# A selective-scan layer with its step sizes spread on GpSimd, its skip factors added on VectorE, and one B-C product in place of two

## What was changed

It acts in both scan layers and nowhere else.

- Softplus takes 6 steps in place of 8: the part lost in 1 + e is e minus ((1 + e) - 1), with no reciprocal.
- GpSimd forms the decays of group 1, and for both groups the step sizes spread over the steps they reach, with both directions summed. VectorE did the decays of group 1 and multiplied sizes with products at 512 elements a partition.
- TensorE forms one B-C product per column, 66 wide, and VectorE reads it twice, shifted by two; before, there were two products of 64. The masked products are summed over both directions once (products_summed), and multiplied into the spread sizes at 256 elements.
- VectorE adds the skip factors onto the diagonal of the sizes times products (skips_added, four instructions for a group), and the diagonals DG and their 16 + 16 matmul instructions are gone. The diagonal's segment sum is zero, so that its exp is one.
- ScalarE takes the exp of group 0's segment sums before the turned copies of both groups, and group 1's after them.

```diff
@@ -49,7 +49,7 @@
...
 LAYERS = 2
 NBC = 2 * DST
-SP_STEPS = 8
+SP_STEPS, SP_ACTS = 6, 2
 NE, R = 4, 16
@@ -172,8 +172,8 @@
...
             return out
         CONV, XS, SZ, DEC, GH, RS = carve((PAIRS - 4) % SLOTS, [(TOK,), (FT, TOK), (FT, TOK), (GROUPS, WAYS, NH, L), (GROUPS, WAYS, NH, L), (GROUPS, GT)])
-        W, DG, GM, XT, YZ, SQ = carve((PAIRS - 3) % SLOTS, [
-            (GROUPS, NH, L), (GROUPS, NH, L), (GROUPS, WAYS, L), (GROUPS, DIN), (GROUPS, FT, GT), (GROUPS, FT, GT)])
+        W, GM, XT, YZ, SQ = carve((PAIRS - 3) % SLOTS, [
+            (GROUPS, NH, L), (GROUPS, WAYS, L), (GROUPS, DIN), (GROUPS, FT, GT), (GROUPS, FT, GT)])
@@ -255,11 +255,11 @@
...
             return [sem(f"{name}{g}") for g in range(GROUPS)]
         dt_filled, x0_filled, bc_filled, z_filled = sem("dt_filled"), sem("x0_filled"), sem("bc_filled"), sem("z_filled")
-        sp_step, sp_exp, sp_ln, ad_made, dec_made = sem("sp_step"), sem("sp_exp"), sem("sp_ln"), sem("ad_made"), sems("dec_made")
+        sp_step, sp_act, ad_made, dec_made = sem("sp_step"), sem("sp_act"), sem("ad_made"), sems("dec_made")
         conv_step, bc_made, x1_made, xs_made, z_made = sem("conv_step"), sem("bc_made"), sem("x1_made"), sem("xs_made"), sem("z_made")
         c_turned, c_placed = sem("c_turned"), sem("c_placed")
-        gs_step, gh_made, x1_filled, xt_filled, seg_filled = sems("gs_step"), sems("gh_made"), sems("x1_filled"), sems("xt_filled"), sems("seg_filled")
-        gm_filled, gm_made, gd_made, dg_made = sem("gm_filled"), sem("gm_made"), sems("gd_made"), sems("dg_made")
+        gf_step, gh_step, x1_filled, xt_filled, seg_filled = sems("gf_step"), sems("gh_step"), sems("x1_filled"), sems("xt_filled"), sems("seg_filled")
+        gm_filled, gm_made, gm_summed, gd_made = sem("gm_filled"), sem("gm_made"), sem("gm_summed"), sems("gd_made")
         xt_made, seg_exp, w_made = sems("xt_made"), sems("seg_exp"), sems("w_made")
         y_filled, yz_made, sq_made, o_filled, ms_filled = sems("y_filled"), sems("yz_made"), sems("sq_made"), sems("o_filled"), sems("ms_filled")
@@ -289,9 +289,16 @@
...
-        def sizes_and_products(g):
-            return DT[:, g, :, :].unsqueeze(3).broadcast_to([P, WAYS, NH, L]), GM[:, g, :, :].unsqueeze(2).broadcast_to([P, WAYS, NH, L])
-
+        GF_STEPS, GH_STEPS = 2, 2
+
+        def sizes_and_reach(g):
+            return DT[:, g, :, :].unsqueeze(3).broadcast_to([P, WAYS, NH, L]), REACH.unsqueeze(2).broadcast_to([P, WAYS, NH, L])
+
+
+        def reaching(g):
+
+            both = GM_PS[g][:, 0:L + 2]
+            return bass.AP(both.tensor, both.offset, [both.ap[0], [2, WAYS], [1, L]])
         def turned(g):
@@ -446,6 +453,25 @@
...
                 pool.tensor_tensor(products[:, 0:n, :], products[:, 0:n, :], products[:, n:2 * n, :], ALU.add).then_inc(wsum_step, 1)
                 n //= 2
+
+            def decays(y, g):
+
+                pool.wait_ge(ad_made, y + 1)
+                wait(pool, seg_filled[g], y)
+                pool.tensor_tensor(DEC[:, g, :, :, :], *decays_and_reach(g), ALU.mult).then_inc(dec_made[g], 1)
+
+            def sizes_by_step(y, g):
+
+                pool.wait_ge(ad_made, y + 1)
+                wait(pool, w_made[g], y)
+                pool.tensor_tensor(GH[:, g, :, :, :], *sizes_and_reach(g), ALU.mult).then_inc(gf_step[g], 1)
+                pool.wait_ge(gf_step[g], GF_STEPS * y + 1)
+                pool.tensor_tensor(GH[:, g, 0, :, :], GH[:, g, 0, :, :], GH[:, g, 1, :, :], ALU.add).then_inc(gf_step[g], 1)
+
+            for y in range(LAYERS):
+                decays(y, 1)
+                for g in range(GROUPS):
+                    sizes_by_step(y, g)
             for t in range(TILES):
@@ -640,32 +666,25 @@
...
             def softplus(y, step):
-                v, m, na, diff, den, r, kept, ln, e, f = (SP[:, n, :] for n in range(10))
+                v, na, e, ln, diff, lost, kept = (SP[:, n, :] for n in range(7))
                 if step == 1:
                     dve.wait_ge(dt_filled, y + 1)
...
                                            small("dtb").unsqueeze(1).broadcast_to([P, GROUPS * WAYS, NH]), ALU.add)
                 elif step == 3:
-                    dve.wait_ge(sp_exp, y + 1)
+                    dve.wait_ge(sp_act, SP_ACTS * y + 1)
                     done = V.tensor_scalar(diff, e, 1.0, 1.0, ALU.add, ALU.subtract)
                 else:
                     dve.wait_ge(sp_step, SP_STEPS * y + step - 1)
                     if step == 2:
-                        V.tensor_scalar(m, v, 0.0, None, ALU.max)
                         done = V.scalar_tensor_tensor(na, v, -1.0, v, ALU.mult, ALU.min)
                     elif step == 4:
-                        V.scalar_tensor_tensor(kept, diff, 0.0, e, ALU.is_equal, ALU.mult)
-                        done = V.scalar_tensor_tensor(den, diff, 0.0, diff, ALU.is_equal, ALU.add)
+                        done = V.tensor_tensor(lost, e, diff, ALU.subtract)
                     elif step == 5:
-                        done = V.reciprocal(r, den)
-                    elif step == 6:
-                        V.tensor_tensor(kept, kept, m, ALU.add)
-                        done = V.tensor_tensor(r, r, e, ALU.mult)
-                    elif step == 7:
-                        dve.wait_ge(sp_ln, y + 1)
-                        done = V.tensor_tensor(f, ln, r, ALU.mult)
+                        done = V.scalar_tensor_tensor(kept, v, 0.0, lost, ALU.max, ALU.add)
                     else:
-                        done = V.tensor_tensor(DT[:, :, :, :].rearrange("p g w h -> p (g w h)"), f, kept, ALU.add)
+                        dve.wait_ge(sp_act, SP_ACTS * (y + 1))
+                        done = V.tensor_tensor(DT[:, :, :, :].rearrange("p g w h -> p (g w h)"), ln, kept, ALU.add)
                 done.then_inc(sp_step, 1)
@@ -694,31 +713,34 @@
...
                 dve.wait_ge(gm_filled, y + 1)
-                V.tensor_tensor(GM[:, g, :, :], GM_PS[g][:, 0:WAYS * L].rearrange("p (w l) -> p w l", l=L), REACH, ALU.mult).then_inc(gm_made, 1)
+                V.tensor_tensor(GM[:, g, :, :], reaching(g), REACH, ALU.mult).then_inc(gm_made, 1)
             def skip_factors(y, g):
...
                 V.tensor_tensor(GD[:, g, :], XT_PS[g][:, P:P + NH], small("drow"), ALU.add).then_inc(gd_made[g], 1)
-            def skip_diagonals(y, g):
+            def skips_added(y, g):
                 dve.wait_ge(gd_made[g], y + 1)
-                V.tensor_tensor(DG[:, g, :, :], GD[:, g, :].unsqueeze(2).broadcast_to([P, NH, L]),
-                                OWN.unsqueeze(1).broadcast_to([P, NH, L]), ALU.mult).then_inc(dg_made[g], 1)
+                dve.wait_ge(gh_step[g], GH_STEPS * y + 1)
+                for h in range(NH):
+                    last = V.scalar_tensor_tensor(GH[:, g, 0, h, :], OWN, GD[:, g, h:h + 1], GH[:, g, 0, h, :], ALU.mult, ALU.add)
+                last.then_inc(gh_step[g], 1)
+
+            def products_summed(y):
+
+                dve.wait_ge(gm_made, GROUPS * (y + 1))
+                V.tensor_tensor(GM[:, :, 0, :], GM[:, :, 0, :], GM[:, :, 1, :], ALU.add).then_inc(gm_summed, 1)
             def scaled_products(y, g):
-
-                dve.wait_ge(gm_made, GROUPS * y + g + 1)
-                V.tensor_tensor(GH[:, g, :, :, :], *sizes_and_products(g), ALU.mult).then_inc(gh_made[g], 1)
-
-            def both_ways(y, g):
-                dve.wait_ge(gh_made[g], y + 1)
-                V.tensor_tensor(GH[:, g, 0, :, :], GH[:, g, 0, :, :], GH[:, g, 1, :, :], ALU.add).then_inc(gs_step[g], 1)
+                dve.wait_ge(gm_summed, y + 1)
+                dve.wait_ge(gf_step[g], GF_STEPS * (y + 1))
+                V.tensor_tensor(GH[:, g, 0, :, :], GH[:, g, 0, :, :], GM[:, g, 0, :].unsqueeze(1).broadcast_to([P, NH, L]), ALU.mult).then_inc(gh_step[g], 1)
             def kernel_of_steps(y, g):
-                dve.wait_ge(gs_step[g], y + 1)
+                dve.wait_ge(gh_step[g], GH_STEPS * (y + 1))
                 dve.wait_ge(seg_exp[g], y + 1)
                 V.tensor_tensor(W[:, g, :, :], W[:, g, :, :], GH[:, g, 0, :, :], ALU.mult).then_inc(w_made[g], 1)
@@ -762,23 +784,23 @@
...
                 for step in range(1, SP_STEPS + 1):
                     softplus(y, step)
-                    if 1 < step < SP_STEPS:
-                        tap(y, step - 2)
+                    if step in (2, 4, 5):
+                        tap(y, (2, 4, 5).index(step))
+                tap(y, 3)
                 log_decays(y)
-                tap(y, TAPS - 1)
-                for g in range(GROUPS):
-                    decays(y, g)
+                for k in range(4, TAPS):
+                    tap(y, k)
+                decays(y, 0)
                 for g in range(GROUPS):
                     reaching_products(y, g)
+                products_summed(y)
                 scaled_products(y, 0)
-                both_ways(y, 0)
                 skip_factors(y, 0)
-                skip_diagonals(y, 0)
+                skips_added(y, 0)
```

(49 more changed lines are left out.)

## What the kernel has to compute

```python
zxbcdt = u @ in_w.T                       # z | xBC | dt2
dt_fw = softplus(dt2[..., :NH] + dt_bias)
dt_bw = softplus(flip(dt2[..., NH:], 1) + dt_bias)
xBC = silu(causal_conv(xBC, conv_w, conv_b))          # 7 taps
xs, Bm, Cm = xBC[..., :DIN], xBC[..., DIN:DIN + DST], xBC[..., DIN + DST:]
A = -exp(A_log)
y_fw = ssm_scan(x4, dt_fw, A, Bm, Cm)
y_bw = flip(ssm_scan(flip(x4), dt_bw, A, flip(Bm), flip(Cm)))
y = shift(y_fw) + shift_back(y_bw)        # each moved by one step
y = y + xs * repeat(xs @ fcD_w.T + D, HD) # the skip
yz = y * silu(z)
y = yz * rsqrt(mean(yz ** 2) + 1e-5) * norm_w
return y @ out_w.T
```

## Where the time went without the edit

| | |
|---|---|
| time, median of 3 | 280.56 us (280.36 to 292.55) |
| profiled execution, its own time | 277.36 us |
| span of its slowest core | 275.6 us (cores: 274.0 to 275.6) |
| granted TensorE clock, mean by core | 0.987 to 1.000 |
| PE busy | 240.0 us (87%) |
| DVE busy | 105.2 us (38%) |
| ACT busy | 80.7 us (29%) |
| POOL busy | 30.6 us (11%) |
| DMA, read and written | 273 GB/s over the span |

### One profiled run, no edit

The page is one execution under the profiler, slowest core; times in us unless marked ns, Lnnn a source line. Parts: engine busy times, 40 slices in busy tenths (PEclk is TensorE's granted clock), DMA queues, the critical chain, the costliest instruction groups (busy, mean ns, idle before and its releaser), DMA issues.

```text
span 275.6 us, 5572 instructions; the slowest of 8 cores (274.0 to 275.6 us)
## 1 busy us (share of the span) xinstructions
PE 240.0 (87%) x2256; PEld 160.1 (58%) x2256; DVE 105.2 (38%) x324; ACT 80.7 (29%) x221; POOL 30.6 (11%) x101
## 2 busy tenths in 40 slices
PE   0189998888699978888989998899979999999994
PEld 0278555555455645555556665565645679888842
DVE  0623111142125324211413343341304346989863
ACT  1014121111112213221112222221311254885753
POOL 7200000000000000000000001220000059000000
PEclk9999999999889999999999999999979999999999
DMA  7999999999999999999999999999999983000004
GB/s 177 296 314 328 328 314 347 319 347 326 329 336 328 341 330 328 335 345 333 340 328 352 321 354 321 339 322 346 327 342 298 338 227 142 2 2 4 2 0 153
DMA packets 8937, 75.54 MB, mean 274 GB/s; under 512 B 1104, under 2 KB 1616, under 8 KB 3920
## 3 DMA queue, kind: packets, MB, share of 16 engines
q1 hardware_dynamic: 8912, 75.19, 82.6%
HBM read 74.14 MB, written 1.05 MB: 273 GB/s over the span
## 4 chain that ended last, share of the span: by engine, by line
DMA 60%; PE 36%; SPq 2%; DVE 1%; issue 1%; ACT 0%
DMA K<-ctx 60%; PE CT_PS L1084 13%; PE S_PS L1322 3%; PE S_PS L1111 2%; PE CTX_PS L1150 2%; PE GEN_PS L1183 1%; SPq L331 1%; PE CT_PS L1183 1%; PE C_PS L1116 1%; PE CTX_PS L1158 1%; PE CTX_PS L1375 1%; PE CT_PS L1386 1%; PE GEN_PS L1330 1%; PE GEN_PS L1395 1%; PE PT_PS L1395 1%
## 5 line engine op out<-in xcount | busy, mean ns | idle before, releaser
L1084 PE MATMUL CT_PS<-K,KEYW 128*64 128x256 f32 x1024 | 125.8, 388 | 17.5 <-DMA K<-ctx 17.0
L1084 PEld LDWEIGHTS CT_PS<-K,KEYW 128*64 128x64 f32 x1024 | 73.2, 138 | 51.3 <-issue 14.1
L501 DVE TENSOR_REDUCE NEGMAX<-S_PS 128x1 f32<-128x257 f32 x32 | 13.5, 421 | 96.0 <-PE S_PS L1111 95.8
L895 ACT ACTIVATE PR<-S_PS,NEGMAX 128x257 f32<-128x257 f32 x32 | 15.3, 477 | 103.9 <-DVE NEGMAX L501 103.9
L422 POOL COPY PL<-PR 128x1 f32<-128x1 f32 x32 | 5.9, 184 | 185.2 <-DVE PR L511 185.2
L888 ACT COPY CT<-CT_PS 128x256 f32<-128x256 f32 x32 | 11.9, 373 | 48.8 <-PE CT_PS L1084 48.8
L1111 PE MATMUL S_PS<-CT,QB 128*128 128x257 f32 x64 | 22.4, 433 | 0.1
L1111 PEld LDWEIGHTS S_PS<-CT,QB 128*128 128x128 f32 x64 | 10.0, 198 | 10.0 <-issue 9.6
L517 DVE TENSOR_TENSOR PD<-PT_PS,CONSTS 32x512 f32<-32x512 f32 x7 | 4.8, 679 | 26.6 <-PE PT_PS L1131 26.6
L1150 PE MATMUL CTX_PS<-PT,C 128*64 128x64 f32 x256 | 14.5, 234 | 0.0
L1124 PE MATMUL PT_PS<-CONSTS,PR 128*128 128x128 f32 x64 | 14.0, 300 | 0.1
(11 more groups left out here) (282 smaller groups left out, 275.6 us busy)
## 6 DMA issues: line engine op xcount, KB each, us to landing
K<-ctx SPq DMA_DIRECT2D x25, 2048.0 KB, 26.0
K<-ctx SPq DMA_DIRECT2D x12, 1024.0 KB, 25.0
X<-x SPq DMA_DIRECT2D x1, 1024.0 KB, 8.1
QUERYW<-queryw SPq DMA_DIRECT2D x1, 1024.0 KB, 10.7
K<-ctx SPq DMA_DIRECT2D x2, 512.0 KB, 24.3
K<-ctx SPq DMA_DIRECT2D x4, 256.0 KB, 24.9
out<-XN SPq DMA_DIRECT2D x4, 256.0 KB, 2.3
WA<-wa SPq DMA_DIRECT2D x1, 784.0 KB, 23.9
```

The source lines that it names most:

```text
L501: V.reduce_max(NEGMAX[:, i % 2:i % 2 + 1], S_PS[i % 2][:, 0:NKV], AX.X, negate=True).then_inc(max_made, 1)
L895: A.activation(PR[:, i % 2, :], S_PS[i % 2][:, 0:NKV], ACT.Exp, bias=NEGMAX[:, one], scale=1.0, accum_out=SUMS[:, one]).then_inc(exp_made, 1)
L1084: last = mm(CT_PS[i % 2][c * LKV:(c + 1) * LKV, 0:KMAIN], WKV[:, e, :], K[:, i % SLOTS, e, c, :], start=e == 0, stop=e == EC - 1)
```

## Forecast, written ahead of the run

The context's transfers bound the kernel until about 230 us, then TensorE's chain in two scan layers. Saving 0.3 to 0.45 us a layer, 0.6 to 0.9 in all: 280.56 - 0.7 = 279.9 us, range 278.7 to 281.3.

## Measured

Run time went up by 0.75%.

The changed kernel took 281.07 us against 279.42 us for the kernel before (medians of 15 runs each). The ratio is 1.0075, with a 95% interval of 1.0048 to 1.0102, so the kernel is 0.75% slower, about 2.1 us. It is not the quotient of the two medians, since it compares only executions outside the slower state that a program on all eight cores falls into now and then. The loss is clear of noise, and it is inside the 2% that count as the same.

A forecast was written before the change was run, and what follows sets the result against it.

The forecast's parts named there:

- a change within 2%: Whole kernel: time within 2% of the kernel before, chance 0.97; faster by over 2% 0.01, slower by over 2% 0.02.
- the one way to a slower kernel: Both layers: GpSimd late or contending harder, W of both groups 2 to 3 us later, kernel 286 us; slower chance 0.02.
- Step 1: Whole kernel: context's transfers bound until about 230 us; in the scan layers, about 14 us each, TensorE almost without a gap.
- Step 2: Scan layer: W of group 0 at about 243.4 us, group 1 at 244.5, last result 244.9 in place of 245.22.
- Step 3: GpSimd in each layer: about 5 us with waits, ending at about 242.5 us, about when TensorE's second turn arrives.
- Step 4: VectorE beside GpSimd: 512-wide addition took 1.05 us; slowing eats most of its savings, with about 1.5 us relief a layer.
- Step 5: Scan layers: the shorter softplus lets GpSimd begin at about 237.4 us.

## Review

### Why the prediction was wrong

The prediction was 279.9 us for a kernel of 280.56 us, 0.7 us faster, in a range of 278.7 to 281.3 us. Measured was a slowdown of 0.75% (interval 0.48% to 1.02%), about 2.1 us; on the scale of the 280.56 us that would be 282.7 us, above the range. The direction was wrong. The most likely outcome by its chances, a change within 2%, came true, but not for its reasons: the one way to a slower kernel that it named was GpSimd, late or contending harder, with both W 2 to 3 us later in each layer. The last W came 0.6 us later, and mainly because of the additions, which were in no term of its sum.

**The main cause.** The skip factors moved from a place where they were nearly free to one where they are not. Before, VectorE made a diagonal matrix in one instruction of 0.42 us a group, and TensorE multiplied it while W, the kernel of steps, was not yet there (its matmuls with W began 0.12 and 0.16 us behind W, as against 0.14 us with nothing between). The change takes those matmuls away, and has VectorE do four 64-wide additions a group (0.86 us alone, 1.15 us beside GpSimd) ahead of W, which TensorE waits for. With this part alone in the kernel before, the stretch from the first layer's projection to the next block's first matmul grew from between 28.9 and 29.0 us to between 30.5 and 30.7 us, and the kernel took 1.0077 of before (interval 1.0046 to 1.0108), as much as the whole change. With this part alone undone in the changed kernel, it fell from 30.43 to 28.79 us. So this part is both enough for the loss of the layers and needed for it.

**Step 1, what bounds: held in part.** The prediction had the context's transfers as the bound up to the layers and TensorE's chain in them, and said that TensorE's matmuls for the skips filled part of a wait. That was right for the kernel before, and it should have led to the question what their replacement costs: removing 1.5 us of matmuls that delayed the results by about 0.02 us could give next to nothing. The bound in the layers did not stay with TensorE, though; in the changed kernel the chain that ended last runs through VectorE's list from its decays to the last W. A smaller slip is in the reading of the B-C products: eight of 64 columns are not taken away but replaced by four of 66, and the end of the segment sums came 0.12 us earlier in the layer and not 0.2 us.

**Step 2, the times of W: failed, and this step decided.** The prediction put the last W of layer 1 at 244.5 us on the clock of the kernel before, which is 0.2 us earlier than before. Measured against the start of the layer, it came at 11.31 us in place of 10.70 us, 0.6 us later. The other group's W, which was to come earlier too, came at 10.07 us in place of 10.02 us. The prediction gave no price at all for the four additions, and spoke of 1.5 us of relief for VectorE. From the start of VectorE's first decays to the end of the last W, its list took 5.80 us before (238.91 to 244.71 us) and 6.50 us after (240.59 to 247.09 us). Of this the skip factors took, up to the start of the next instruction, 0.68 us before and 1.97 us after (243.96 to 245.03 and 245.77 to 246.67 us), which is 1.3 us more a layer, while all the rest of the list became only 0.6 us shorter.

**Step 3, GpSimd in time: held.** Its five instructions took 5.1 us (239.34 to 244.44 us), as the 5 us predicted, and ended 8.66 us into the layer, where the prediction had 8.5 us. VectorE did not wait for them. With their width cut to one column in 64, it was durations on VectorE that changed.

**Step 4, the slowing by GpSimd: the right mechanism, mis-sized.** From one row of an addition (1.05 us for 512 elements; the GpSimd instruction beside it is not the one whose row was shown, which had ended by then, but the sums that follow it) the prediction said that the slowing would eat most of VectorE's savings and still leave a gain. It ate all of what the move to GpSimd saved: decays of 512 elements took 1.34 us where they took 0.64 us, products of 256 elements 1.15 us where they took 0.42 us. With all of GpSimd's work given back to VectorE the stretch was 30.33 us, with it on GpSimd 30.43 us. The rows look like a block and not like a shared rate, as far as GpSimd's roughly measured spans tell: VectorE's decays, 0.68 us long when alone, ended 0.55 us behind GpSimd's instruction that ran when they began (240.34 to 241.38 us). And a later one of GpSimd ran from 242.48 to 243.57 us, and VectorE's, begun at 242.70 us, ended at 243.85 us, 0.28 us behind it, though it takes 0.41 us alone. The Trainium skill, "SBUF — State Buffer", section "Who interferes with whom", says that a VectorE instruction with two SBUF inputs contends with a GpSimd instruction that reads SBUF, and that the one which comes second is blocked until the first ends. The trace agrees for VectorE's two instructions, and it fits the other direction: GpSimd's sum of 256 elements took 1.06 us when VectorE's decays ran on for 0.47 us behind its start, and 0.79 us when VectorE's product ran on for 0.20 us. The taps of the convolution, with one input in PSUM, took 1.46 us for three beside GpSimd, and 1.46 us where GpSimd's work was cut away.

**Step 5, the shorter softplus: no gain.** The prediction had GpSimd start on the strength of it, and that came: the step sizes were ready 2.98 us into the layer in place of 4.40 us, and GpSimd started at 3.56 us. But VectorE's own decays began 4.81 us into the layer in place of 4.90 us. Taps of the convolution that had stood between the steps now stand behind them, and the chain has a gap of 0.36 us on VectorE ahead of the last step, which suggests that most of what was removed had filled waits; it was not tried by itself.

**What the prediction left out: the clock.** The removed matmuls had kept TensorE busy while W was made, and the prediction had no term for what their going does to the clock. In the two profiled executions of the changed kernel 7 of 16 cores had a granted clock of 0.5 right behind the second layer, and took 4.3 to 4.8 us instead of 3.3 us to the next block. With the waits filled in part by matmuls whose results are overwritten, 0 of 8 cores did. The time counts the slowest core, so this falls on top of the 1.5 us on a run in which such a core is the last. The Trainium skill, "TensorE: Matmul & The Clock Gate", section "HAM oscillation — how this bites in real kernels", describes a matmul kernel in which TensorE waits for DMA in every round and starts the next one at the lower clock. The traces agree in so far as every fall stood behind waits for W, and 0 of 24 cores fell where matmuls filled these waits (the kernel before, the skip products back on TensorE, the added matmuls). They do not show that the waits are enough: with the additions put into the kernel before, and with GpSimd's work on VectorE, TensorE waited 1.2 and 1.6 us for the two groups' W in the two layers, as against 1.3 and 1.6 us, and 0 of 16 cores fell.

**What stays open.** Why the clock fell on 7 of 16 cores in one kernel and on none of 16 in two others with nearly the same waits is not settled; the 0.1 us more of waiting and GpSimd's work are both candidates, and neither was tried by itself. What the fall costs in whole time isn't measured either: the ratios are 1.0075 and 1.0063 with it, 1.0037 with the waits filled, and 1.0077 and 1.0041 in the two kernels that waited and kept their clock, with intervals that overlap. And the single product and the shorter softplus were not run alone; with the skips back on TensorE they and the work on GpSimd together make the stretch 0.1 to 0.25 us shorter than before. Two kernels that both have the additions and no work on GpSimd differ in nothing but these parts and the order of steps: 30.52 to 30.72 us without them and 30.32 to 30.34 us with them, so together they are worth 0.2 to 0.4 us there.

### What to carry to other kernels

Before work is moved off an engine, look at whether it stood in a wait: matmuls that filled TensorE's wait for W cost next to nothing, and their replacement in front of W cost 1.6 us of a 29 us stretch. Price the replacement on its new engine in its own shape, four narrow instructions at 0.86 us and not one at 0.42 us. And take relief of VectorE by GpSimd as nothing until VectorE's two-input instructions beside it are priced at GpSimd's durations; here they cancelled within 0.1 us.

### What the runs showed of the hardware that was not expected

- VectorE's product of 256 elements with both inputs in SBUF took 0.41 us alone and 1.15 us when it began 0.22 us behind a GpSimd instruction of 1.09 us. The taps with one input in PSUM were not slowed.
- TensorE's granted clock fell to 0.5 right behind a layer with waits of 0.7 and 0.8 us in it, on 3 and 4 of 8 cores in two executions of the same kernel, and cost these cores 1.1 to 1.6 us in the 3.3 us stretch behind it. Two kernels whose waits were the same within 0.1 us had no such core.
